# Condition matrices of an AdaLN feed-forward kernel by one 32-row gather, a round trip through DRAM and a mask product on GpSimd

## What was changed

The condition numbers are loaded one to a partition (32 partitions). One indirect DMA on GpSimd fetches 32 rows of 1024 values, a whole matrix each, into `cw_picked`. ScalarE's queue stores them to a DRAM scratch tensor `picked` and, when that has landed, loads them back in the layout of 128 partitions by 8 tiles by 32 values. GpSimd multiplies each pair of tiles, broadcast four times, with a mask of four 32x32 blocks, which writes `cw_diag` whole. The index matmul, its integer steps, the zero fill and VectorE's copies are gone. ScalarE issues the store after its first sum of absolute values and the load back after its second. VectorE's first mean now stands ahead of its second sum, and the inverse mean is two steps instead of three.

```diff
-            sp.dma_start(cond_i[:], cond.rearrange("(t b) -> b t", b=PER_TILE), allow_slow_non_contiguous=True).then_inc(cond_in, 16)
+            sp.dma_start(cond_i[:], cond.rearrange("(n o) -> n o", o=1)).then_inc(cond_in, 16)
...
+        cond_rows = cond_w.rearrange("s c d -> s (c d)")
+        picked_rows = picked.rearrange("(t b) (c d) -> (b c) t d", b=PER_TILE, c=CHAN)
...
         def _(pool):
+            pool.memset(blocks[:], 1.0).then_inc(blocks_made, 1)
+            pool.wait_ge(cond_in, 16)
+            pool.indirect_dma_start(cw_picked[:], None, cond_rows,
+                                    bass.IndirectOffsetOnAxis(ap=cond_i[:].bitcast(UINT32), axis=0)).then_inc(picked_in, 16)
+            pool.wait_ge(blocks_made, 1)
+            pool.affine_select(out=blocks[:], in_=blocks[:], ...)
+            pool.wait_ge(blocks_made, 2)
+            pool.affine_select(out=blocks[:], in_=blocks[:], ...)
...
-            pool.memset(cw_diag[:], 0.0).then_inc(diag_zero, 1)
-
-            def gather(t):
-
-                pool.indirect_dma_start(cw_rows[:, t, :], None, cond_rows,
-                                        bass.IndirectOffsetOnAxis(ap=row_idx[:, t:t + 1].bitcast(UINT32), axis=0)
-                                        ).then_inc(cw_in[t // 2], 16)
+            def diagonal(p):
+
+                t = slice(2 * p, 2 * p + 2)
+                pool.tensor_tensor(cw_diag[:, t].rearrange("p t (b d) -> p t b d", b=PER_TILE),
+                                   cw_rows[:, t].unsqueeze(2).to_broadcast([P, 2, PER_TILE, CHAN]),
+                                   blocks[:].unsqueeze(1).to_broadcast([P, 2, PER_TILE, CHAN]), ALU.mult).then_inc(diag_ready, 1)
...
-            pool.wait_ge(idx_ready, 1)
-            for t in range(TILES):
-                gather(t)
+            pool.wait_ge(blocks_made, 3)
+            pool.wait_ge(cw_in, 16)
+            for p in range(PAIRS):
+                diagonal(p)
...
             abs_sum_half(0, 0)                                     # ScalarE
+            act.wait_ge(picked_in, 16)
+            act.dma_start(picked, cw_picked[:]).then_inc(picked_out, 16)
             abs_sum_half(1, 0)
+            act.wait_ge(picked_out, 16)
+            act.dma_start(cw_rows[:], picked_rows).then_inc(cw_in, 16)
             tanh(0)
...
-            def diagonal(p):                                       # VectorE
-
-                dve.wait_ge(cw_in[p], 32)
-                for b in range(PER_TILE):
-                    s = slice(b * CHAN, (b + 1) * CHAN)
-                    dve.tensor_copy(cw_diag[s, 2 * p:2 * p + 2, s], cw_rows[s, 2 * p:2 * p + 2, :]).then_inc(diag_ready[p], 1)
...
                 dve.wait_ge(tot_ready, m + 1)
-                dve.tensor_scalar(mean_abs[:, m:m + 1], tot_ps[m], 1.0 / n_weights, None, ALU.mult).then_inc(mean_ready, 1)
-                dve.wait_ge(mean_ready, m + 1)
-                dve.tensor_scalar(eps_mean[:, m:m + 1], mean_abs[:, m:m + 1], EPS, None, ALU.add).then_inc(mean_step, 1)
+                dve.tensor_scalar(eps_mean[:, m:m + 1], tot_ps[m], 1.0 / n_weights, EPS, ALU.mult, ALU.add).then_inc(mean_step, 1)
                 dve.wait_ge(mean_step, m + 1)
                 dve.reciprocal(inv_mean[:, m:m + 1], eps_mean[:, m:m + 1]).then_inc(inv_ready, 1)
+                dve.tensor_scalar(mean_abs[:, m:m + 1], tot_ps[m], 1.0 / n_weights, None, ALU.mult).then_inc(mean_ready, 1)
...
             abs_sum_half(0)
+            mean(0)
             abs_sum_half(1)
-            mean(0)
-            dve.wait_ge(diag_zero, 1)
-            diagonal(0)
             mean(1)
-            diagonal(1)
             x_gains(0)
             x_peak_of(0)
-            diagonal(2)
             x_gains(1)
-            diagonal(3)
...
-            pe.wait_ge(group_made, 3)                              # TensorE
-            pe.wait_ge(cond_cast, 1)
-            pe.matmul(idx_ps, group32[:], cond_f[:], start=True, stop=True).then_inc(idx_summed, 1)
             def condition(p):
 
-                pe.wait_ge(diag_ready[p], PER_TILE)
+                pe.wait_ge(diag_ready, p + 1)
```

More of the change, by code:

```diff
@@ L32, with adaln_ffn @@
 ROUNDER = float(2 ** 23 + 0x6600)
-def adaln_ffn(nc, x, cond, cond_w, w1, g1, w2, g2, w3, g3, out):
+def adaln_ffn(nc, x, cond, cond_w, w1, g1, w2, g2, w3, g3, picked, out):
     ctx = ExitStack()
@@ L50, in adaln_ffn @@
         w_sb = [sb("w1_sb", [P, KH, FEAT]), sb("w2_sb", [P, KH, FEAT]), sb("w3_sb", [P, KD, HID])]
-        cond_i = sb("cond_i", [PER_TILE, TILES], INT32)
+        cond_i = sb("cond_i", [BATCH, 1], INT32)
+        cw_picked = sb("cw_picked", [BATCH, CHAN * CHAN])
         ident = sb("ident", [P, P], FP16)
         ones = sb("ones", [P, P])
-        group32 = sb("group32", [PER_TILE, P])
-        part_i = sb("part_i", [P, 1], INT32)
-        chan_i = sb("chan_i", [P, 1], INT32)
+        blocks = sb("blocks", [P, PER_TILE, CHAN])
         rounder = sb("rounder", [P, 1])
@@ L60, in adaln_ffn @@
         roots = sb("roots", [P, 2, 2])
-        cond_f = sb("cond_f", [PER_TILE, TILES])
-        row_idx = sb("row_idx", [P, TILES], INT32)
         cw_rows = sb("cw_rows", [P, TILES, CHAN])
@@ L114, in adaln_ffn @@
         xt_ps = [y_ps[i][:, :].bitcast(FP16) for i in range(2)]
-        idx_ps = y_ps[1][:, 0:TILES]
         tot_ps = [y_ps[1][:, 16:17], y_ps[0][:, 16:17], y_ps[1][:, 18:19]]
@@ L121, in adaln_ffn @@
         x_in = [sem(f"x_in{p}") for p in range(PAIRS)]
-        cw_in = [sem(f"cw_in{p}") for p in range(PAIRS)]
+        picked_in, picked_out, cw_in = sem("picked_in"), sem("picked_out"), sem("cw_in")
         stored = sem("stored")
-        group_made, part_made, ones_made, ident_made = sem("group_made"), sem("part_made"), sem("ones_made"), sem("ident_made")
+        blocks_made, ones_made, ident_made = sem("blocks_made"), sem("ones_made"), sem("ident_made")
         xr_a, wq_a = sem("xr_a"), sem("wq_a")
-        rounder_made, roots_made, diag_zero = sem("rounder_made"), sem("roots_made"), sem("diag_zero")
-        cond_cast, chan_made, idx_summed, idx_ready = sem("cond_cast"), sem("chan_made"), sem("idx_summed"), sem("idx_ready")
-        diag_ready = [sem(f"diag{p}_ready") for p in range(PAIRS)]
+        rounder_made, roots_made, diag_ready = sem("rounder_made"), sem("roots_made"), sem("diag_ready")
         abs_a, abs_v, tot_ready, mean_ready, inv_ready = sem("abs_a"), sem("abs_v"), sem("tot_ready"), sem("mean_ready"), sem("inv_ready")
@@ L150, in adaln_ffn @@
         out_rows = out.rearrange("b c f -> (b c) f").rearrange("(t p) f -> p t f", p=P)
-        cond_rows = cond_w.rearrange("s c d -> (s c) d")
+        cond_rows = cond_w.rearrange("s c d -> s (c d)")
+        picked_rows = picked.rearrange("(t b) (c d) -> (b c) t d", b=PER_TILE, c=CHAN)
         w_rows = [w1.rearrange("(j p) d -> p j d", p=P), w2.rearrange("(j p) d -> p j d", p=P),
@@ L195, in _ @@
         def _(pool):
[L197 to L204, removed]
+            pool.memset(blocks[:], 1.0).then_inc(blocks_made, 1)
[3 more added lines that the diff above has]
+            pool.wait_ge(blocks_made, 1)
+            pool.affine_select(out=blocks[:], in_=blocks[:], compare_op=ALU.is_ge, fill=0.0, base=0,
+                               pattern=[[-CHAN, PER_TILE], [0, CHAN]], channel_multiplier=1).then_inc(blocks_made, 1)
+            pool.wait_ge(blocks_made, 2)
+            pool.affine_select(out=blocks[:], in_=blocks[:], compare_op=ALU.is_ge, fill=0.0, base=CHAN - 1,
+                               pattern=[[CHAN, PER_TILE], [0, CHAN]], channel_multiplier=-1).then_inc(blocks_made, 1)
             pool.memset(ones[:], 1.0).then_inc(ones_made, 1)
@@ L418, in _ @@
         def _(dve):
[L420 to L426, removed]
             def abs_sum_half(m):
@@ L646, in total @@
                 if m == 0:
-                    pe.wait_ge(idx_ready, 1)
                     pe.wait_ge(ones_made, 1)
@@ L797 @@
     out = nc.dram_tensor("out", inputs["x"].shape, FP32, kind="ExternalOutput").ap()
-    adaln_ffn(nc, *args, out)
+    picked = nc.dram_tensor("picked", (BATCH, CHAN * CHAN), FP32, kind="Internal").ap()
+    adaln_ffn(nc, *args, picked, out)
     got = run_bass_kernel_spmd(nc, [arrays], core_ids=[0])
```

## The computation

```python
def cond(x, conditions, weights):          # x (32, 32, 256), conditions (32,), weights (200, 32, 32)
    w = weights[conditions]
    return einsum('bct,bcd->bdt', x, w)

def linear_bit(x, w, g):
    y = g * x * rsqrt(mean(x * x, -1) + 1e-8)
    scale = 127 / clip(max(abs(y), -1), 1e-4, None)
    xq = clip(round(y * scale), -128, 127) / scale
    s = mean(abs(w))
    wq = round(tanh(w / (s + 1e-8))) * arctanh(s)
    return einsum('bsd,od->bso', xq, wq)

c = cond(x, conditions, weights)
h = silu(linear_bit(c, w1, g1)) * linear_bit(c, w2, g2)   # w1, w2 (1024, 256)
return x + linear_bit(h, w3, g3)                          # w3 (256, 1024)
```

## The kernel as it stood

| | |
|---|---|
| time, median of 3 runs | 75.95 us (75.61 to 77.03) |
| time of the profiled execution | 75.84 us |
| its span in the trace | 74.1 us |
| busy: PE, DVE, ACT, POOL | 47.4, 55.3, 47.6, 51.7 us |
| mean granted TensorE clock | 0.885 of full speed |
| chain that ended last, shares | POOL 29%, issue 22%, ACT 17%, PE 10%, DMA 8%, DVE 8% |

### Profiler output for the unedited kernel

One profiled execution on the slowest core, in us unless ns is written; L12 is line 12 of the kernel. 1 busy time (PEld: TensorE's weight loads), 2 busy tenths in 40 slices (PEclk: granted clock), 3 DMA queues, 4 the chain that ended last, 5 costly groups with the idle time before them and its releaser, 6 DMA issues.

```text
span 74.1 us, 1062 instructions
## 1 busy us (share of the span) xinstructions
PE 47.4 (64%) x298; PEld 31.8 (43%) x302; DVE 55.3 (75%) x116; ACT 47.6 (64%) x70; POOL 51.7 (70%) x94
## 2 busy tenths in 40 slices
PE   0300508990899934985996199997989744039950
PEld 0200507780787822371631054764554432037830
DVE  0203368469999999976678957999999897998650
ACT  5115517599879996993948963979898968060000
POOL 5878686454558869850689899999989898960100
PEclk9999999999555598579999955999999999995699
DMA  0699988982900000000000000020202020020212
GB/s 0 117 386 347 343 259 287 279 284 74 371 15 0 0 0 0 4 0 9 4 0 0 0 0 0 4 71 0 75 4 71 0 71 0 0 71 0 71 48 94
DMA packets 5369, 6.22 MB, mean 84 GB/s; under 512 B 500, under 2 KB 4980, under 8 KB 5364
## 3 DMA queue, kind: packets, MB, share of 16 engines
q1 hardware_dynamic: 5108, 6.03, 25.4%
q0 software_dynamic: 256, 0.13, 0.8%
HBM read 5.11 MB, written 1.05 MB: 83 GB/s over the span
## 4 chain that ended last, share of the span: by engine, by line
POOL 29%; issue 22%; ACT 17%; PE 10%; DMA 8%; DVE 8%; SPq 2%; POOLq 0%; DVEq 0%
POOL hg L319 15%; DMA w_sb<-in_L_ffn_w 8%; ACT w_int L340 5%; PE y_ps L757 5%; ACT x_sq_junk L345 3%; PE a_ps L640 3%; ACT xr L352 3%; POOL h_deq L296 2%; POOL h_root L310 2%; PE t_ps L746 2%; DVE xg L466 2%; DVE hid L539 2%; ACT hr L406 2%; DVE x_peak L471 2%; POOL h_base L305 2%
## 5 line engine op out<-in xcount | busy, mean ns | idle before, releaser
L319 POOL TENSOR_TENSOR hg<-hid,g_all 128x1024 f32<-128x1024 f32 x7 | 16.5, 2359 | 3.1 <-DVE hid L539 3.1
L406 ACT ACTIVATE hr<-hg,rounder,h_scale 128x1024 f32<-128x1024 f32 x7 | 8.7, 1242 | 5.8 <-DVE h_scale L562 5.8
L713 PE MATMUL v_ps<-w_t,xq_t 128*128 128x512 bf16 x30 | 9.5, 437 | 3.2 <-DVE hid L539 3.2
L539 DVE SCALAR_TENSOR_TENSOR hid<-v_ps,x_deq,gate 128x1024 f32<-128x1024 f32 x8 | 10.2, 1272 | 1.3 <-ACT gate L392 0.7
L713 PE MATMUL a_ps<-w_t,xq_t 128*128 128x512 bf16 x30 | 9.1, 426 | 2.6 <-ACT w_t L358 1.3
L548 DVE TENSOR_REDUCE h_peak<-hg 128x1 f32<-128x1024 f32 x8 | 9.7, 1214 | 1.1 <-POOL hg L319 1.1
L392 ACT ACTIVATE gate<-a_ps,x_deq 128x1024 f32<-128x1024 f32 x8 | 8.8, 1102 | 2.2 <-PE a_ps L713 2.1
L757 PE MATMUL y_ps<-w_t,hq_t 128*128 128x256 bf16 x64 | 9.5, 300 | 1.1 <-DVE hq_t L569 1.1
L218 POOL DMA_INDIRECT cw_rows<-in_L_cond_weights,row_idx x8 | 7.9, 983 | 2.4 <-issue 2.1
L640 PE MATMUL a_ps<-x_sb,cw_diag 128*128 128x256 f32 x16 | 7.6, 638 | 2.1 <-DVE cw_diag L439 2.0
L746 PE MATMUL t_ps<-ident,hr 128*128 128x128 f16 x64 | 5.9, 244 | 4.2 <-ACT hr L406 4.2
(11 more groups left out here) (73 smaller groups left out, 92.3 us busy)
## 6 DMA issues: line engine op xcount, KB each, us to landing
w_sb<-in_L_ffn_w SPq DMA_DIRECT2D x6, 512.0 KB, 4.1
x_sb<-in_x SPq DMA_DIRECT2D x4, 256.0 KB, 3.1
out<-x_sb SPq DMA_DIRECT2D x8, 128.0 KB, 1.7
g_all<-in_L_ffn_g SPq DMA_DIRECT2D x1, 512.0 KB, 4.2
g<-in_L_ffn_g SPq DMA_DIRECT2D x2, 128.0 KB
cw_rows<-in_L_cond_weights,row_idx POOLq DMA_INDIRECT x8
cond_i<-in_itok_B SPq DMA_DIRECT2D x1, 0.1 KB
```

The source lines that it names most:

```text
L319: pool.tensor_tensor(hg[:, b], hid[:, b], g3_all[:], ALU.mult).then_inc(hg_ready, 1)
L406: act.activation(hr[:, t % 2], hg[:, t % 2], ACT.Identity, scale=h_scale[:, t % 2:t % 2 + 1], bias=rounder[:]).then_inc(hr_ready, 1)
L539: dve.scalar_tensor_tensor(hid[:, t % 2], v_ps[:], x_deq[:, 1, t // 2, t % 2:t % 2 + 1], gate[:, t % 2], ALU.mult, ALU.mult).then_inc(hid_ ...
L713: last = pe.matmul(ps[:, n * HALF:(n + 1) * HALF], xq_t[:, which, c, t * P:(t + 1) * P], w_t[which][:, c, n * HALF:(n + 1) * HALF], start= ...
```

## Forecast, written ahead of the run

Bound: ScalarE's near-gapless chain from 20.8 us into GpSimd's arctanh and gate. Serial gather, store, load back and product put first squares at 16.7 and third squares 1.5 us late; with late loads plus 1.8: 77.7 us, 8 in 10 76.1 to 80.0.

## On the chip

Change in run time: +4.8%.

| | before | after |
|---|---|---|
| median | 75.86 us (75.52 to 77.03, 10 runs) | 79.85 us (78.67 to 81.19, 10 runs) |
| ratio to before | | 1.048 (95% interval 1.043 to 1.053) |
| profiled execution, its span | 75.84, 74.1 us | 79.29, 77.6 us |
| busy PE, DVE, ACT, POOL | 47.4, 55.3, 47.6, 51.7 us | 42.8, 51.9, 47.4, 46.7 us |

Every engine has as much work as before or less, and the kernel is 4.8% slower. The granted clock of TensorE is not the reason: in the profiled executions its mean was 0.885 of full speed before and is 0.956 now.

What follows compares the result with a forecast made beforehand.

Steps and rivals of the forecast that it cites:

- Which side: Whole kernel: slower by over 2% chance 0.56, within 2% 0.38, faster by over 2% 0.06.
- The term that was mis-sized: the gather: GpSimd's gather of 4 KB rows, issued near 2.5 us, lands near 6.5, since a weight half takes 4.1 us.
- The other transfers: After the gather: 128 KB store sent at about 6.7 us lands at 9.6; load back, some 4.2 us, lands near 13.9.
- The way from the last landing to the first squares: After the load back near 13.9 us: GpSimd product 0.6 us, wait and first condition matmuls; first squares at about 16.7.
- How the delay is handed on: ScalarE, 5.6 us of work to third squares, 0.8 us wait gone: they begin at 22.3, 1.5 us late, passed to the end.
- The small extra: Late x and weights add a little, raising the 1.5 us delay of the third squares to plus 1.8 us.
- The freed VectorE: Sixteen VectorE copies removed: relieved of over 3 us, but VectorE is not what ScalarE lacks.
- The way to the other side: Round trip lands by 12 us, diagonals not queued behind VectorE's maxima, third squares 0.3 us earlier: 75.6 us; faster 0.06.

## Looking back

### Why the prediction was right in kind and low in size

**The main cause, shown.** The condition matrices now come by three transfers in series, gather, store to DRAM and load back, which land at 16.4 us. ScalarE's first squares of the conditioned x begin at 19.43 us instead of 14.49, and 4.0 us of that reach the first gate (36.79 us against 32.77) and 3.6 the end (the ratio 1.048 of 75.86 us; the medians are 79.85 and 75.86). With the gather and the store left out and a plain load of 32 fixed matrices in their place, everything else of the change kept, the first gate came at 31.96 us and the kernel ran at 0.982 of the time before. So the transfers cost 4.8 us at the first gate, and of the whole time between 3.8 us (79.85 less 76.06, the medians) and 5 us (the ratios 1.048 less 0.982, of 75.86 us). The rest of the change gives back 0.8 us at the gate; in the whole time it is 1.3 us by a ratio from three executions and nothing by the medians of all (76.06 against 76.10 us), so its size there stays open.

**Which side: right.** The prediction said 77.7 us, 76.1 to 80.0, and slower as the likeliest. Its point was 2.2 us low, and the change of 4.0 us was over twice the 1.8 it gave: the time fell inside the range by 0.15 us, which is the width of the range and not the accuracy of the sum.

**The term that was mis-sized: the gather.** The prediction let the gather, issued near 2.5 us, land near 6.5, "since a weight half takes 4.1 us". It landed at 9.16. With no loads ahead of it, or with one weight half of 512 KB ahead, it took 3.2 to 3.3 us from issue to landing; behind the three halves (1.5 MB) that the kernel issues first it took 6.5, and no packet of it moved between 4 and 7 us. The median time of one half was taken for a transfer that queued behind the first three. The trace before had two signs of it. The third weight half, issued at 2.21 us, took 5.79 us in its chain of waits:

```profile
2.21 5.79 DMA w_sb<-in_L_ffn_w
```

And the first of its eight gathers began at 3.83 us, and no packet of GpSimd's queue moved before 6.8:

```profile
3.83 1.24 POOL L218 DMA_INDIRECT cw_rows<-in_L_cond_weights,row_idx  x1 [0.28 <-DVE row_idx L426]
```

**The other transfers: right.** The store was put at 2.9 us and took 3.1; the load back in 128-byte pieces at 4.2 to 4.3 and took 4.1. The way from the last landing to the first squares was put at 2.8 us and took 3.0 (GpSimd's product 0.72 instead of 0.6). Of the 2.7 us by which the first squares came later than forecast (19.43 against 16.7), 2.5 are the gather's.

**How the delay is handed on: right.** The prediction gave ScalarE 5.6 us of work from the first to the third squares and a wait of 0.8 us saved there; it was 5.4 us, against 6.3 before. So 4.9 us of delay became 4.0. With tanh of w2 moved into ScalarE's idle time the gate came 0.73 us earlier, which shows that the fixed order hands on that part; the other 3.3 us stayed, as the second squares then waited for their own late matmuls (to 21.3 us). The small extra of 0.3 us for late weights and x was not needed: the end is not later than the gate is, but 0.4 us less late (3.6 us by the ratio against 4.02).

**The freed VectorE: right.** It lost 3.4 us of work (55.3 to 51.9) and the kernel did not become faster by it while the transfers were on the path. Only with the gather and the store left out does it show, in third squares at 20.00 us instead of 20.81.

**The way to the other side** needed the round trip to land by 12 us and gave third squares 0.3 us earlier than before. No kernel with the round trip came so far: with the gather no longer queued and the load back sent at once it landed at 14.0 us and the kernel took 78.4 us. There the first squares (17.75 us) waited no longer for the trip but for the total of w2 ahead in TensorE's order (it ended at 15.8 us), whose weights had been held back for the gather. With the matrices there early, in the kernel without gather and store, the third squares came 0.8 us earlier than before, so the 0.3 us were, if anything, too little. No order of issue tried here came below the time before.

### What to carry to other kernels

Count a chain of small transfers by the queue that each meets, not by its bytes: here 128 KB three times cost 13.7 us in series, of which over 3 us was one gather standing behind loads that had been issued ahead. A transfer on which the first work depends can be issued ahead of bulk loads, but what is held back for it comes late: with all loads held back the kernel was no faster (80.8 us in one execution, against 79.85), and with all but the first weight half held back it gained only together with an earlier load back (78.4 us). And a transfer that waits in an engine's own program order is held by whatever stands before it. Removing work from an engine that the path does not wait for (here VectorE and GpSimd) bought nothing as long as its replacement lay on the path.

### What the runs showed of the hardware

A gather issued from GpSimd took 3.2 us with no other load running, and 3.3 us with 512 KB of loads from another queue ahead, but 6.5 us with 1.5 MB ahead. The kernel with no other load ran once. In the last case the other queue moved 1.11 MB between 4 and 7 us, and the gather, whose work on GpSimd had ended at 3.8 us, had no packet in that time. The Trainium skill (DMA: Bandwidth & Descriptors, Queues, rings and completion order) says that each DMA engine goes round the queues that have work, packet by packet; by that the gather should have had its share from about 4.5 us, where its packets began when it was alone. The trace does not show such sharing there; it does from 7 to 8 us, when the three halves issued ahead were nearly through (about 1.4 of their 1.6 MB moved by 7 us): then 231 packets of the other queue and 42 of the gather moved side by side. The 4.5 us supposes that its descriptors were ready as early as when it was alone. Whether the gather waited in the DMA engines or for its descriptors was not tried.

The store of 128 KB to DRAM took 3.1 us beside the weight loads, and the same amount of output 1.7 us where no loads ran. A load of 128 KB in 128-byte pieces took 2.8 us when it was issued ahead of all weights, and 3.7 to 4.9 us beside them.
